# Block key products of a recurrence: where their copies and the down products stand in a batch

**Profile.** How to read it: one execution, slowest core, us unless ns; L and a number is a source line. 1 busy time by engine, 2 the same in 40 slices (tenths; PEclk the granted TensorE clock), 3 DMA queues, 4 the chain that set the end, 5 groups by cost and what they waited for, 6 DMA issues and landing times. The chain is left out here.

```text
span 897.6 us, 13748 instructions; the slowest of 8 cores (889.9 to 897.6 us)
## 1 busy us (share of the span) xinstructions
PE 722.9 (81%) x4320; PEld 436.4 (49%) x4320; DVE 537.0 (60%) x2128; ACT 372.9 (42%) x958; POOL 112.3 (13%) x235
## 2 busy tenths in 40 slices
PE   1499699999579999456787687888757999995996
PEld 0244336666445566423344454555424556653564
DVE  4867256656525677448565759689844557612643
ACT  2245356555345565334423233343323446653221
POOL 0010014434122334220000000000013000000000
PEclk9999799999877799857757669688878679986999
DMA  4230397000100000024023324151020600000000
GB/s 123 55 98 0 61 147 218 1 1 2 48 9 1 1 2 1 7 58 132 3 66 17 93 42 82 47 78 62 5 79 11 201 1 3 1 1 0 1 1 12
DMA packets 43687, 39.74 MB, mean 44 GB/s; under 512 B 14768, under 2 KB 35664, under 8 KB 43488
## 3 DMA queue, kind: packets, MB, share of 16 engines
q1 hardware_dynamic: 43616, 38.88, 19.2%
HBM read 37.36 MB, written 6.75 MB: 49 GB/s over the span
## 5 line engine op out<-in xcount | busy, mean ns | idle before, releaser
L889 POOL TENSOR_SCALAR a_probs<-a_probs,a_rinv 128x512 f32<-128x512 f32 (+3 forms) x128 | 76.6, 612 | 147.5 <-DVE a_rinv L1075 147.5
L1755 DVE TENSOR_TENSOR_SCAN d_results<-l_terms,l_bounds 128x81 f32<-128x81 f32 (+9 forms) x256 | 80.5, 314 | 11.3 <-DMA d_gram<-grams 8.3
L1767 DVE TENSOR_TENSOR l_terms<-d_gram,d_results 128x6 f32<-128x6 f32 (+9 forms) x525 | 74.5, 195 | 0.1
L931 PE MATMUL ps<-a_KT,a_QT 64*128 64x512 f32 (+3 forms) x256 | 69.0, 598 | 2.5 <-ACT a_probs L1002 1.0
L942 PEld LDWEIGHTS ps<-ident,a_probs 128*128 128x128 f32 x416 | 45.6, 144 | 44.0 <-POOL a_probs L889 38.5
L942 PE MATMUL ps<-ident,a_probs 128*128 128x128 f32 x416 | 62.0, 289 | 4.6 <-ACT a_PT L1015 3.3
L1062 DVE TENSOR_REDUCE a_top<-ps 128x1 f32<-128x512 f32 x64 | 41.4, 686 | 36.9 <-PE ps L931 36.9
L955 PE MATMUL ps<-a_PT,a_V 128*64 128x128 f32 x832 | 61.8, 288 | 0.0
L1923 PE MATMUL ps<-l_w,d_hT 128*128 128x128 f32 x256 | 60.1, 354 | 0.7 <-ACT d_weighted L2020 0.6
L1002 ACT ACTIVATE a_probs<-ps,a_top 128x512 f32<-128x512 f32 x64 | 43.5, 685 | 40.9 <-DVE a_top L1062 40.9
L2735 ACT ACTIVATE a_PT<-ps 128x512 f32<-128x512 f32 (+1 forms) x96 | 45.5, 529 | 34.7 <-PE ps L2579 22.6
(11 more groups left out here) (439 smaller groups left out, 1486.5 us busy)
## 6 DMA issues: line engine op xcount, KB each, us to landing
d_gram<-grams SPq DMA_DIRECT2D x28, 336.0 KB, 3.8
copies<-table SPq DMA_DIRECT2D x1, 5120.0 KB, 35.6
bias<-copies SPq DMA_DIRECT2D x4, 1024.0 KB, 13.0
l_w<-in_L_ffn_W_dram SPq DMA_DIRECT2D x16, 256.0 KB, 6.1
bias<-in_all_latents_dram SPq DMA_DIRECT2D x8, 256.0 KB, 5.2
l_wg<-in_L_ffn_wg_dram SPq DMA_DIRECT2D x8, 192.0 KB, 5.2
l_wu<-in_L_ffn_wu_dram SPq DMA_DIRECT2D x8, 192.0 KB, 5.2
l_wd<-in_L_ffn_wd_dram SPq DMA_DIRECT2D x8, 192.0 KB, 5.3
```

The costliest lines, as they stand in the source:

```text
L889: nc.gpsimd.tensor_scalar(probs[:, n % PROBS, 0:width], probs[:, n % PROBS, 0:width], rinv[:, n:n + 1], 1.0, ALU.mult, ALU.mult).then_inc( ...
L931: nc.tensor.matmul(c.ps[n % S_BANKS][:, 0:a.keys(m) * P], queries, keys, start=True, stop=True).then_inc(scored, 1)
L1755: return nc.vector.tensor_tensor_scan(line(results, p % (2 * PAIR)), line(terms, term_at(p)), line(bounds, bound_at(p)), 0.0, ALU.subtract ...
L1767: return nc.vector.tensor_tensor(to, coefs, both(p).unsqueeze(2).unsqueeze(3).broadcast_to([P, 2, n, 3]), ALU.mult)
```

**Timings so far.**

| | us |
|---|---|
| time, median of 3 runs | 900.92 (900.53 to 910.03) |
| profiled execution: its own time | 900.57 |
| its span on the slowest core (889.9 to 897.6 over the cores) | 897.6 |
| busy in the span: PE / DVE / ACT / POOL | 722.9 / 537.0 / 372.9 / 112.3 |

**Computes.**

```python
def _L2_attn_ref(...):                      # 1 x 512 tokens, 16 heads of 8
    q = _l2norm(q); k = _l2norm(k)
    def step(state, qkv):
        q_t, k_t, v_t = qkv
        v_old = jnp.einsum('bhd,bhde->bhe', k_t, state)
        delta = jnp.clip(v_t - v_old, -CLAMP, CLAMP)
        update = jnp.clip(BETA * k_t[..., :, None] * delta[..., None, :], -CLAMP, CLAMP)
        state = state + update
        m = jnp.max(jnp.abs(state), axis=(-2, -1), keepdims=True)
        state = jnp.where(m > STATE_CAP, state * 0.9, state)
        o = jnp.clip(jnp.einsum('bhij,bhj->bhi', state, q_t), -CLAMP, CLAMP)
        return (state, o)
    final_state, outs = jax.lax.scan(step, state0, (qT, kT, vT))
    ...
def _L2_ffn_ref(inputs, Wg, bg, Wt, bt, W1, b1, W2, b2):   # 8 experts
    ...
    h = jax.nn.gelu(jnp.einsum('td,edf->etf', x, W1) + b1[:, None, :])
    eo = jnp.einsum('etf,efd->etd', h, W2) + b2[:, None, :]
    out = jnp.einsum('te,etd->td', w, eo)
```

**Modification.** In the recurrence, blocks 0 and 1 have four products made in each of batches 0 to 3, on four banks; blocks 2 and 3 as before two in each of batches 1 to 4 of the block ahead. Batches 0 and 1 make theirs ahead of the up products and copy them in the same batch; later copies stand in the next batch's ScalarE work, behind the scaling. Each down product stands whole behind the base product. In the projection, the fill of `gather` goes from GpSimd to VectorE, and the write of its diagonal further down.

```diff
@@ -1476,7 +1476,6 @@
                 lane_of = c.ident[:].rearrange("p (h d) -> p d h", d=DN).unsqueeze(3)
                 nc.gpsimd.tensor_copy(spread[:].rearrange("p d (h e) -> p d h e", e=DN),
                                       lane_of.broadcast_to([P, DN, H, DN])).then_inc(filled, 1)
-                nc.gpsimd.memset(k.gather[:], 0.0).then_inc(filled, 1)
                 nc.gpsimd.memset(bounds[:], OPEN).then_inc(cleared, 1)
                 nc.gpsimd.memset(terms[:, :, :, CUT:], 0.0).then_inc(cleared, 1)
 
@@ -1560,15 +1559,9 @@
                 chain.link(nc.vector.tensor_copy(k.same_head[:].rearrange("p (h d) -> p h d", d=DN),
                                                  k.of_head[:].unsqueeze(2).broadcast_to([P, H, DN])))
                 chain.link(nc.vector.tensor_scalar(k.minus_beta[:], k.same_head[:], -BETA, None, ALU.mult))
+                nc.vector.memset(k.gather[:], 0.0).then_inc(filled, 1)
                 chain.mark(nc.vector.memset(k.delta[:], 0.0))
                 chain.mark(nc.vector.memset(key3[:, COUPLES:, :], 0.0))
-                dve.wait_ge(filled, 2)
-
-                diagonal = bass.AP(tensor=k.gather[:].tensor, offset=k.gather[:].offset,
-                                   ap=[[DN * P, P], [P + 1, DN], [DN, H]])
-                chain.mark(nc.vector.tensor_scalar(diagonal, k.of_head[:].unsqueeze(1).broadcast_to([P, DN, H]), -BETA,
-                                                   None, ALU.mult))
-
                 def unit(i, n, to):
 
                     dve.wait_ge(rooted, i + 1)
@@ -1600,6 +1593,12 @@
                                                  k.size[:, 0:first].unsqueeze(2).broadcast_to([P, first, 2])))
                 chain.mark(nc.vector.tensor_copy(
                     terms[:, 0:first, :, BASE:BASE + 1].rearrange("p n g o -> p n (g o)"), start3[:, 0:first]))
+                dve.wait_ge(filled, 2)
+
+                diagonal = bass.AP(tensor=k.gather[:].tensor, offset=k.gather[:].offset,
+                                   ap=[[DN * P, P], [P + 1, DN], [DN, H]])
+                chain.mark(nc.vector.tensor_scalar(diagonal, k.of_head[:].unsqueeze(1).broadcast_to([P, DN, H]), -BETA,
+                                                   None, ALU.mult))
                 unit(1, "q", k.q)
                 for d in range(1, DN, 2):
                     dve.wait_ge(spread_made, d + 1)
@@ -1673,10 +1672,23 @@
         def fills_of(m):
 
             b, i = divmod(m, PER_BLOCK)
-            if m < 2:
-                return [(0, range(4 * m + x, 4 * m + x + 2)) for x in (0, 2)]
-            x = i - (2 if b == 0 else 1)
-            return [(b + 1, range(2 * x, 2 * x + 2))] if b + 1 < blocks and 0 <= x < 4 else []
+            if m < 4:
+                return [(m // 2, range(4 * (m % 2), 4 * (m % 2) + 4))]
+            if b == 0 or b + 1 >= blocks or not 1 <= i <= 4:
+                return []
+            return [(b + 1, range(2 * (i - 1), 2 * i))]
+
+        def early_fills(m):
+
+            return fills_of(m) if m < 2 else []
+
+        def late_fills(m):
+
+            return fills_of(m) if m >= 2 else []
+
+        def fill_bank(b, n):
+
+            return c.ps[(3, 4, 1, 2)[n % 4] if b < 2 else (3, 4)[n % 2]]
 
         def fill_number(b, n):
 
@@ -1890,12 +1902,12 @@
 
                     cols = BLOCK_COLUMNS
                     for n in numbers:
-                        pe.wait_ge(gram_copied, fill_number(b, n) + 1 - len(numbers))
+                        pe.wait_ge(gram_copied, fill_number(b, n) + 1 - (4 if b < 2 else 2))
                     for x in range(2):
                         for n in numbers:
                             rows = slice(32 * (n % 4), 32 * (n % 4 + 1))
                             product = nc.tensor.matmul(
-                                c.ps[fill_banks[n % len(numbers)]][:, x * cols:(x + 1) * cols],
+                                fill_bank(b, n)[:, x * cols:(x + 1) * cols],
                                 own_key[rows, 2 * (n // 4) + x, b * P:(b + 1) * P],
                                 k.key3[rows, b * PER_BLOCK * PAIR:b * PER_BLOCK * PAIR + cols // 3, :].rearrange(
                                     "p n c -> p (n c)"), start=True, stop=True)
@@ -1948,8 +1960,6 @@
                             pe.wait_ge(carried, passed(m - 1))
                         nc.tensor.matmul(c.ps[base_bank][:, 0:3 * n], c.ident[:],
                                          k.start3[:, targets, :].rearrange("p n c -> p (n c)"), start=True, stop=False)
-                    for n in downs_of(m):
-                        down(n, (0,))
                     if m >= 1:
                         if m >= 2:
                             pe.wait_ge(masked, m - 1)
@@ -1957,8 +1967,6 @@
                         b, rows = (m - 1) // PER_BLOCK, slice(0, rows_of(m - 1).stop)
                         nc.tensor.matmul(c.ps[state_bank][:, P:2 * P], k.turned_key[rows, b * P:(b + 1) * P],
                                          turned_delta[rows, :], start=True, stop=True).then_inc(gathered, 1)
-                    for n in downs_of(m):
-                        down(n, (1,))
                     if m >= 1:
                         first, n = base_targets(m)
                         pe.wait_ge(masked, m)
@@ -1972,14 +1980,18 @@
                                                  k.key3[:, rows, :].rearrange("p n c -> p (n c)"), start=True,
                                                  stop=True).then_inc(passed_on, 1)
                     for n in downs_of(m):
-                        down(n, (2, 3))
+                        if n < 2:
+                            pe.wait_ge(gram_copied, fill_number(1, fills))
+                        down(n, range(f_tiles))
+                    for b, numbers in early_fills(m):
+                        fill(b, numbers)
                     for n in ups_of(m):
                         e, f = divmod(n, f_tiles)
                         if n >= 2:
                             pe.wait_ge(gelued, n)
                         nc.tensor.matmul(up_bank(n)[:], k.w1[:, e, f * P:(f + 1) * P], c.xnT[:, 0, :], start=True,
                                          stop=True).then_inc(up_done, 1)
-                    for b, numbers in fills_of(m):
+                    for b, numbers in late_fills(m):
                         fill(b, numbers)
                     for e in added_after(m):
                         add_up(e)
@@ -2003,7 +2015,7 @@
                 def copy_fill(b, n):
 
                     number, cols = fill_number(b, n), BLOCK_COLUMNS
-                    bank = c.ps[fill_banks[n % 2]]
+                    bank = fill_bank(b, n)
                     act.wait_ge(gram_made, number + 1)
                     if b > 0 and n == 0:
                         act.wait_ge(written, 16 * (PER_BLOCK * b - EARLY))
@@ -2068,7 +2080,10 @@
                             base_copied, 1)
                         for n in downs_of(m - 1):
                             scale(n)
-                    for b, numbers in fills_of(m):
+                        for b, numbers in late_fills(m - 1):
+                            for n in numbers:
+                                copy_fill(b, n)
+                    for b, numbers in early_fills(m):
                         for n in numbers:
                             copy_fill(b, n)
         st.end()
```

**Estimate beforehand.** VectorE has the work in the recurrence, stretched by waits for the state product (43.1 us) and block rows (8.3 us). Gains 4 + 6 + 4 - 3 = 11 us gave 889.5 us, 8 times in 10 between 880.5 and 898.

**Outcome.** The kernel now needs 3.2% less time.

The changed kernel takes 872.68 us (870.83 to 875.08) against 900.72 for the kernel before: a ratio of 0.9675, 95% interval 0.9598 to 0.9751. The profiled execution took 875.08 us, its span on the slowest core is 872.9 us (864.5 to 872.9 over the cores; 889.9 to 897.6 before).

What follows compares the result with a forecast made beforehand.

Steps and rivals of the forecast that it cites:

- Batches 9 to 12 and 17 to 20 gain 8 x 0.5 = 4 us: Recurrence batches making blocks 2 and 3's key products: copies leave the chain between batches, 0.5 us gained each, 4 us.
- its rival: TensorE stays on its lower clock; downs behind the base in 28 batches cost 22 us, near 910 us; slower by over 1%: 0.05.
- Four products take about 3.5 us instead of 2.7, so batches 2 and 3 gain nothing: First block, batches 2 and 3: four products each, about 3.5 us, against 1.77 + 0.93 = 2.7 before; no gain.
- forecast to gain 2 us: Batches 0 and 1 gain some 2 us each, as their products no longer stand behind the up product.
- The first block was forecast at 4 us: First block of the recurrence: batches 0 and 1 gain some 2 us each, 2 and 3 nothing; 4 us in all.
- The wait for block 1's rows mostly goes, 6 us: VectorE's 7.9 us wait for block 1's rows from DRAM: copies end two batches sooner, so 6 us gained.
- The longer work behind the base costs 3 us: In batches 9 to 12 and 17 to 20 the whole down product behind the base lengthens TensorE's work: 3 us lost.
- The projection was counted as nothing: The projection's moved fill was counted as no gain and no loss.

**Why the prediction was wrong.**

The kernel became 28 us faster (872.68 against 900.72 us, ratio 0.9675), 3.2%; 889.5 us was forecast, with a range down to 880.5.

Two parts of the change carry the gain, and the runs do not rank them: ScalarE's copies of the key products, moved off the way from one batch to the next, and the new schedule of the first two blocks' products. Before, in each batch that makes key products, ScalarE copied them (0.93 us) ahead of the copy that releases the next batch, so TensorE's products, ScalarE's copies and TensorE's next turn ran one after the other, with TensorE idle for 1.23 us each time. Moving the copies back into the batch that makes them, with all else as changed, took the kernel to 0.993 of the time before (by the medians); moving only the copies gave 0.9837 (0.9763 to 0.9911) by itself. With the schedule of the first two blocks undone alone the ratio was 0.9895 (0.9800 to 0.9989) instead of 0.9675. The whole down product gave nothing: with it undone alone 0.9605 (0.9530 to 0.9680), and made alone it cost time, 1.0105 (1.0031 to 1.0180).

The two steps of the forecast that failed are the sizes of these two gains: 4 us each, where the profiled core shows 17.5 and 16.9. Point by point, by the releases of batches (the starts of the copy that keeps a batch's deltas) on the profiled core before and after. The forecast's statements, in italics, number batches by m from 0; the rest counts them from one, so the n-th release ends the batch with m = n - 1:

- *Batches 9 to 12 and 17 to 20 gain 8 x 0.5 = 4 us.* This is the step that failed most. From the ninth release to the thirteenth the kernel took 32.55 us before and 21.63 after; from the seventeenth to the twenty-first 29.87 and 23.33: 17.5 us, 2.2 a batch. The forecast had seen the copies leave the way, but gave no working for its 0.5 us; the stop of 1.23 us that goes with the copy is already more. Nor did it let TensorE's clock rise: its rival priced the downs at the lower clock, 1.2 GHz, throughout. But the lower clock went with the stops. In the kernel before, eight passes of key products took 0.98 us, TensorE stood for 1.23 us, and the next batch's eight took 1.77:

```profile
508.05 0.98 PE L1897 MATMUL ps<-l_key,d_own_key 32*128 32x210 f32 x8
510.26 0.41 PE L1943 MATMUL ps<-ident,l_delta 128*32 128x128 f32 x2 [1.23 <-ACT l_delta L2036]
...
515.56 1.77 PE L1897 MATMUL ps<-l_key,d_own_key 32*128 32x210 f32 x8
```

The mean granted clock of batches 10 to 13 rose from 0.69 to 0.92 with the stops gone, fell to 0.61 with only the copies put back, and was 0.91 where only the copies had been moved. A batch at the full clock then costs about 4.8 us where VectorE sets it. How the 2.2 us divide between the stop and the clock was not measured apart.
- *Four products take about 3.5 us instead of 2.7, so batches 2 and 3 gain nothing.* Wrong: each product takes its keys from one of four bands of 32 rows (partitions), and four products on four bands took 0.99 us for 16 passes, where two on two bands took 0.98 us for 8 at the same clock, and 1.78 against 1.77 at the lower. The page TensorEngine Tiling (Array Packing) of the Trainium skill says, under Key Properties, that tiles operate independently and can load weights and multiply in parallel; this trace agrees, 0.99 against 0.98. These two batches took 4.00 and 4.81 us instead of 7.73 and 7.72, and the one ahead of them, forecast to gain 2 us, 4.98 instead of 10.57: its products came in two lots with a wait for a copy between (first line, kernel before), and now in one (second line, after).

```profile
444.46 1.77 PE L1897 MATMUL ps<-l_key,d_own_key 32*128 32x210 f32 x8 [1.11 <-ACT d_block_gram L2010]
435.14 0.99 PE L1909 MATMUL ps<-l_key,d_own_key 32*128 32x210 f32 x16
```

The first block was forecast at 4 us; by the eighth release the kernel was 16.9 us ahead (488.75 against 471.85), about 1 us of it from the projection.
- *The wait for block 1's rows mostly goes, 6 us.* Right in size: the ninth batch took 12.62 us from release to release before and 5.47 after, 7.15 less (over the cores 6.3 to 12.6 before and 4.7 to 5.5 after). The reason was half right: the last copies now stand just ahead of the fifth release where they stood just ahead of the sixth, one batch sooner and not two, but that one batch lasts 8.1 us in the kernel after.
- *The longer work behind the base costs 3 us.* The sign was right, the size too small: with the whole down as its only change the kernel is 1% slower. In the last seven batches the changed kernel is 7.0 us slower (43.04 against 36.07), at a granted clock of 0.68 instead of 0.86, with 6.4 us a batch at the lower clock. Over all cores these batches took 36.3 to 43.0 us, and with the downs in pieces 35.1 to 37.8. But TensorE had stood for 5.90 us just before, for block 3's rows, where the kernel before shows 0.82, and with the whole down as the only change the batches took 36.0 to 37.4; so how much of the 7 us is the downs' stays open.
- *Not in the sum:* what faster batches give back. The rows of blocks 2 and 3 still need 10 to 12 us from the first write to the first read (503.60 to 515.33 for block 2), and the batches that once hid this became shorter: the seventeenth took 10.00 us instead of 5.04 and the twenty-fifth 9.62 instead of 4.76, 9.8 us lost.

16.9 + 7.15 + 17.5 gained, 9.8 and 7.0 given back, and 0.8 us from the six batches between: 25.5 us at the last release (640.10 against 614.57), where the two profiled spans differ by 24.7. The two gains together were forecast some 26 us too small; that the time missed by less is luck, as losses that were not in the sum, or too small in it, hid half of this.

The projection was counted as nothing. Its last copy starts 0.6 us sooner after the kernel's start (420.43 against 421.01), though the stage began 0.6 us later: about 1 us, 0.36 of it from a clamp of VectorE that took 0.92 us instead of 1.28.

The forecast's strongest way to a slower kernel, near 910 us (TensorE on its lower clock with the downs behind the base), did happen in the last batches and with the downs moved alone; it was outweighed.

**What to carry to other kernels.**

A copy that no one needs soon does not belong ahead of the instruction that releases the next turn of a loop, even where its engine is mostly idle: what counts is the place in the queue, and here the stop cost twice, since TensorE's clock was lower with it (0.61 to 0.69 of full speed against 0.91 to 0.92). Before work is priced at the lower clock, ask whether the change removes stops that go with it. And where a loop gets faster, look at the transfers that its old pace was hiding: here two round trips through DRAM took 9.8 us back.

**What the runs showed of the hardware.**

In these runs products on different bands of 32 rows cost TensorE the time of one band: 16 passes on four bands 0.99 us, 8 on two 0.98, and 1.02 us when all passes of a product stand together in the queue. Written while GpSimd filled the bounds (1.69 us from 400.34) and then the terms, the small diagonal took VectorE 2.27 us and ended 0.3 us after the second fill; moved to where GpSimd was idle it took 0.28. The page SBUF — State Buffer of the Trainium skill says under Who interferes with whom that a shared port of VectorE and GpSimd is held by one of them at a time; the two durations agree with that, though no run here changed it alone.
